# Wide attention of a four-layer transformer kernel: another order of the steps on TensorE and ScalarE, and the values' projections two at a time

## The chip, the cores and the metric

The kernel runs on one core of a Trainium2 chip. The metric is the time of one execution in device microseconds. Before the change the median of three runs is 1850.63 us (1849.74 to 1851.54); the profiled execution took 1850.84 us and its span in the profile is 1848.8 us.

## The reference, cut to what matters

Four layers, each an attention and a feed-forward part with gated residuals, over x of 32 sequences of 128 tokens and 128 features (in `wide_attention`: B = 32, S = 128). The third attention is the wide one, the only part that the change touches:

```python
xn = layernorm(x, ln_gamma, ln_beta)
q = (xn @ w_q).reshape(B, 128, 16, 64)           # 16 heads of 64
k, v = split(context @ w_kv)                     # both B x 128 x 16 x 64
attn = softmax(einsum('bqhd,bkhd->bhqk', q * 64 ** -0.5, k))
out = einsum('bhqk,bkhd->bqhd', attn, v).reshape(B, 128, 1024)
x = x + tanh(g) * (out @ w_out + b_out) * tanh(gate)
```

## The kernel before, in words

`wide_attention` works on pairs: one pair p is one sequence (b = p // 2) and 8 of its 16 heads, so there are 64 pairs, in batches of two. Every engine runs the same loop over steps t (`for t in STEPS_OF`, from -2 to 70), and in each step does one stage of several pairs: a software pipeline written by hand. The stages of a step on TensorE (PE), with their lines in the profile:

- `scores(t)`, L560: 8 matmuls of a 64-row contraction, 4 heads each into the two banks s0 and s1. They serve the row maximum alone.
- `project("k", t + 2)` and `project("q", t + 2)`, L529 with outputs of 128x128: 12 matmuls each, keys and queries of the pair two steps ahead, in fp16 halves (high and low part, three products).
- `turn_max`, L568, in even steps: the maxima of a batch transposed (bank mt).
- `scoresT(t - 3)`, L580 and L584: 32 matmuls, again of 64-row contractions, into the fixed banks 2 and 3: the transposed scores minus the maximum.
- `project_values(t)`, L529 with outputs of 128x512: 3 matmuls, the values of the pair's heads.
- `values(2(t - 4))` and `values(2(t - 4) + 1)`, L599 to L601: 24 matmuls of 65 columns, probabilities by values.
- `turn_out(t - 5)`, L609, 4 transposes, and in odd steps `project_out`, L616, 16 fp32 matmuls.

ScalarE (ACT) takes the high halves out of the banks (`high`, L663; `high_values`, L670), copies the maxima (`store_max`, L657), makes each exponential twice, to fp16 and to fp32 (`exps`, L651 and L652), copies the turned output (`store_out`, L676), and in every fourth step (t = 0, 4, ... 56) casts the inputs of the next two sequences (`stage`, L682, two casts). VectorE (DVE) takes the maxima (`row_max`, L713), the low halves (`low`, L721; `low_values`, L729), normalises (L737, L742) and adds to x (L748, L750). GpSimd (POOL) makes the low half of the exponentials (`low_half`, L785), and in every fourth step, between its two low halves of the step, the low part of the staged inputs (`stage_low`, L780, two subtractions that wait for the two casts of ScalarE):

```python
for t in STEPS_OF:
    if ok(t - ST):
        low_half(2 * (t - ST))
    if t % 4 == 0 and (t + 4) // 4 < NG:
        stage_low((t + 4) // 4)
    if ok(t - ST):
        low_half(2 * (t - ST) + 1)
```

`values(n)` waits for `plo_pool` to reach n + 1, that is for the low half n. `low_half` of a step's exponentials is used by `values` of the next step.

Six of the eight banks form a ring. `USERS` lists the banks' users of an even and an odd step in the order in which they get one; a user waits until the reader of the bank's user six places earlier is done (`bank_before`). A user that comes up in the list is thus tied to one six places ahead of it. Banks 2 and 3 are not in the ring: `scoresT` waits for both exponentials of the pair before (`exp_done`).

Of the kernel before, what the change touches and what calls it, by code (L numbers as in the profile page):

```python
# [125 lines left out]
def body(nc, A, out, B, upto, ctx):  # L126
# [309 lines left out]
    def wide_attention(l):  # L436
# [49 lines left out]
            return 0 <= p < NPAIR  # L486


        USERS = (("s0", "s1", "k", "mt", "q", "v", "p0", "p1", "ot"), ("s0", "s1", "k", "q", "v", "p0", "p1", "ot", "yt"))
        LAG = {"s0": 0, "s1": 0, "k": -AHEAD, "q": -AHEAD, "v": 0, "p0": PV, "p1": PV, "ot": TURN, "mt": MAX_T, "yt": OUT}  # L490
        RING = (0, 1, 4, 5, 6, 7)

        def turn_of(user, p):
            t = p + LAG[user]
            return 9 * t + USERS[t % 2].index(user)

        def bank(user, p):
            return PS[RING[turn_of(user, p) % 6]]
# [1 line left out]
        def bank_before(user, p):  # L500

            n = turn_of(user, p) - 6
            while n >= -9 * AHEAD:
                t, i = divmod(n, 9)
                one = USERS[t % 2][i]
                q = t - LAG[one]
                if ok(q):
                    return {"s0": ("max_done", 2 * q + 1), "s1": ("max_done", 2 * q + 2), "k": ("lo_kq", 2 * q + 1),
                            "q": ("lo_kq", 2 * q + 2), "v": ("lo_v", q + 1), "p0": ("o_done", 2 * q + 1), "p1": ("o_done", 2 * q + 2),
                            "ot": ("ot_stored", q + 1), "mt": ("mt_stored", q // 2 + 1), "yt": ("x_done", q // 2 + 1)}[one]  # L510
                n -= 6
            return None
# [6 lines left out]
        def tensor(pe):  # L519
# [21 lines left out]
                last.then_inc(s[f"{kind}p_ready"], 1)  # L541

            def project_values(p):
                ps = free("v", p)
                b, i = divmod(p, 2)
                tok = slice(128 * (b % 2), 128 * (b % 2) + 128)
                halves_product(ps[:], lambda x: c16[:, (b // 2) % 2, x, tok],
                               lambda y: w16["wv"][:, y, 512 * i:512 * i + 512]).then_inc(s["v_ready"], 1)
# [75 lines left out]
            for t in STEPS_OF:  # L624
                if ok(t):
                    scores(t)
                if ok(t + AHEAD):
                    project("k", t + AHEAD)
                if t % 2 == 0 and ok(t - MAX_T):
                    turn_max((t - MAX_T) // 2)  # L630
                if ok(t - ST):
                    scoresT(t - ST)
                if ok(t + AHEAD):
                    project("q", t + AHEAD)
                if ok(t):
                    project_values(t)
                if ok(t - PV):
                    values(2 * (t - PV))
                    values(2 * (t - PV) + 1)
                if ok(t - TURN):  # L640
                    turn_out(t - TURN)
                if t % 2 == 1 and ok(t - OUT):
                    project_out((t - OUT) // 2)


        def scalar(act):
            def exps(n):
                act.wait_ge(s["st_ready"], n + 1)
                wait(act, s["pv_done"], n - 3)
                wait(act, s["plo_pool"], n - 3)  # L650
                act.activation(Phi[:, n % 4, :], PS[2 + n % 2][:], ACT.Exp, scale=scale)  # L651
                act.activation(P32[:, n % 4, :], PS[2 + n % 2][:], ACT.Exp, scale=scale).then_inc(s["exp_done"], 1)  # L652

            def store_max(b):
                act.wait_ge(s["mt_ready"], b + 1)
                wait(act, s["st_ready"], 4 * (b - 1))
                act.copy(mT[:, b % 2, :], bank("mt", 2 * b)[:, 0:64].bitcast(FP16)).then_inc(s["mt_stored"], 1)  # L657

            def high(kind, p):
                act.wait_ge(s[f"{kind}p_ready"], p + 1)  # L660
                wait(act, s["st_ready"], 2 * (p - 7))
                src = bank(kind, p)[:].rearrange("p (c t) -> p c t", c=4)
                act.activation(half_heads(K if kind == "k" else Q, p, 0), src, ACT.Copy, scale=1.0 / W_SCALE).then_inc(s[f"hi_{kind}"], 1)  # L663

            def high_values(p):
                b, i = divmod(p, 2)
                act.wait_ge(s["v_ready"], p + 1)
                wait(act, s["pv_done"], 2 * (p - 7))
                src = bank("v", p)[:].rearrange("p (h d) -> p h d", d=dh)
                act.activation(V[b % 4][:, 0, 8 * i:8 * i + 8, 0:dh], src, ACT.Copy, scale=1.0 / W_SCALE).then_inc(s["hi_v"], 1)  # L670

            def store_out(p):
                b, i = divmod(p, 2)
                act.wait_ge(s["ot_ready"], p + 1)
                wait(act, s["yt_ready"], b - 1)
                act.copy(oT[:, b % 2, 4 * i:4 * i + 4, :], bank("ot", p)[:].rearrange("p (c t) -> p c t", c=4)).then_inc(s["ot_stored"], 1)  # L676

            def stage(g):
                wait(act, s["v_ready"], 4 * (g - 1))
                wait(act, s["qp_ready"], 4 * (g - 1))  # L680
                for dst, src in ((c16, ctxT), (x16g, xnT)):
                    act.copy(dst[:, g % 2, 0, :], src[:, 256 * g:256 * g + 256]).then_inc(s["in_hi"], 1)  # L682

            stage(0)
            act.wait_ge(s["row_ready"], 1)
            act.copy(bias_row, PS[2][:, 0:128]).then_inc(s["row_set"], 1)
            for t in STEPS_OF:
                if ok(t + AHEAD):
                    high("k", t + AHEAD)
                if t % 2 == 0 and ok(t - MAX_T):  # L690
                    store_max((t - MAX_T) // 2)
                if ok(t - ST):
                    exps(2 * (t - ST))
                if ok(t + AHEAD):
                    high("q", t + AHEAD)
                if ok(t):
                    high_values(t)
                if ok(t - ST):
                    exps(2 * (t - ST) + 1)
                if ok(t - TURN):  # L700
                    store_out(t - TURN)
                if t % 4 == 0 and (t + 4) // 4 < NG:
                    stage((t + 4) // 4)


        def vector(dve):
# [17 lines left out]
            def low_values(p):  # L724
                b, i = divmod(p, 2)
                dve.wait_ge(s["hi_v"], p + 1)
                src = bank("v", p)[:].rearrange("p (h d) -> p h d", d=dh)
                hi, lo = (V[b % 4][:, x, 8 * i:8 * i + 8, 0:dh] for x in range(2))
                dve.scalar_tensor_tensor(lo, src, 1.0 / W_SCALE, hi, ALU.mult, ALU.subtract).then_inc(s["lo_v"], 1)  # L729

# [30 lines left out]
            for t in STEPS_OF:  # L761
# [5 lines left out]
                if ok(t + AHEAD):  # L767
                    low("k", t + AHEAD)
                    low("q", t + AHEAD)
                if ok(t):  # L770
                    low_values(t)
                if ok(t - PV):
                    normalise(2 * (t - PV))
                    normalise(2 * (t - PV) + 1)
# [1600 lines left out]
```

## Time and profile before

| | |
|---|---|
| median of 3 runs | 1850.63 us |
| the profiled execution, its time | 1850.84 us |
| its span in the profile | 1848.8 us |
| share of the span: PE, DVE, ACT, POOL | 80%, 64%, 63%, 52% |
| granted TensorE clock, mean | 0.885 of full |
| wide attention, first projection to last addition | 953.9 to 1337.7 us |
| in it, scores of step 6 to scores of step 62 | 989.05 to 1308.52 us |

The profile is of one execution. An engine's busy time is the union of its instructions' durations; matmuls are pipelined, so one lasts about 0.22 us in the trace while the next starts 0.03 to 0.06 us later: how long a group of matmuls takes is read from the start of the group to the start of the next. On ScalarE and VectorE instructions that follow without a wait overlap too. The rest of the kernel (the other three attentions, the feed-forward parts) is not touched.

### The profile page before, as it was taken

The numbers are of one execution on the slowest core, as the hardware profiler recorded it, in microseconds if no ns is written. First come the engines' busy times: TensorE is split into PE (matmuls) and PEld (weight loads), VectorE is DVE, ScalarE is ACT, GpSimd is POOL, SyncE is SP. The second block draws the span as 40 slices with busy tenths as digits, with TensorE's granted clock in tenths as the row PEclk, the third lists the DMA queues.
The fourth block names the chain that finished last, engine by engine and source line by source line (L and its number), as shares of the span: only waits on it lengthen the run. The fifth ranks groups of instructions, "written<-read, shape, count | busy, mean of one in ns | idle before, by whom it ended". The sixth has DMA issues, their size and how long they took to land. (4 is left out here: it accounts for less than half of the span.)

```text
span 1848.8 us, 50176 instructions
## 1 busy us (share of the span) xinstructions
PE 1476.3 (80%) x17632; PEld 1032.3 (56%) x17647; DVE 1188.5 (64%) x2804; ACT 1167.2 (63%) x2291; POOL 968.9 (52%) x934
## 2 busy tenths in 40 slices
PE   4698997599975999579649999999865599945886
PEld 2366664355543666335337888888722366634664
DVE  4466764677765877466667777777545587756332
ACT  3366677455554999567657777777553499962432
POOL 3366676144444889435544444444412488964553
PEclk7899997699986999579869999999967699955999
DMA  5322220000003332010000000000002333131110
GB/s 149 81 61 62 64 60 9 6 1 1 1 14 87 96 96 60 1 46 1 5 1 3 2 3 3 3 3 3 2 7 104 90 95 94 45 92 33 43 51 16
DMA packets 75666, 73.58 MB, mean 40 GB/s; under 512 B 10580, under 2 KB 69434, under 8 KB 75204
## 3 DMA queue, kind: packets, MB, share of 16 engines
q1 hardware_dynamic: 72340, 64.50, 12.1%
q0 software_dynamic: 3120, 6.30, 1.2%
q8 instruction: 132, 2.16, 0.5%
q14 instruction: 74, 0.61, 0.1%
HBM read 40.23 MB, written 25.62 MB: 36 GB/s over the span
## 5 line engine op out<-in xcount | busy, mean ns | idle before, releaser
L1213 POOL TENSOR_TENSOR work<-work 128x512 f16<-128x512 f32 x384 | 435.3, 1161 | 151.5 <-ACT work L1051 143.7
L1125 DVE TENSOR_REDUCE work<-bank 128x4 f16<-128x512 f32 x384 | 257.3, 690 | 67.2 <-PE bank L970 64.8
L1050 ACT ACTIVATE work<-bank 128x512 f16<-128x512 f32 x384 | 242.9, 633 | 86.6 <-PE bank L982 80.0
L1051 ACT ACTIVATE work<-bank 128x512 f32<-128x512 f32 x384 | 243.8, 635 | 0.0
L785 POOL TENSOR_TENSOR work<-work 128x512 f16<-128x512 f32 x128 | 147.8, 1160 | 177.4 <-ACT work L652 176.2
L1633 POOL TENSOR_TENSOR work<-work 128x512 f16<-128x512 f32 x112 | 129.8, 1161 | 188.8 <-ACT work L1627 187.7
L1571 PE MATMUL bank<-xnT,stacks 128*128 128x512 f16 x744 | 189.1, 384 | 6.8 <-DVE work L1645 4.0
L970 PE MATMUL bank<-stacks 128*128 128x512 f16 x384 | 149.6, 392 | 31.2 <-DMA stacks<-in_k_rows 21.2
L997 PE MATMUL bank<-stacks,work 128*128 128x9 f16 x1536 | 152.5, 168 | 8.7 <-POOL work L1213 6.7
L354 POOL TENSOR_TENSOR ln_small<-ln_small,minus_half 128x4 f32<-128x4 f32 x72 | 73.6, 1023 | 148.7 <-DVE ln_small L323 148.7
L982 PE MATMUL bank<-work,stacks 128*128 128x128 f16 x1536 | 150.7, 221 | 1.0 <-ACT work L1051 0.4
L999 PE MATMUL bank<-stacks,work 128*128 128x9 f16 x1536 | 151.4, 167 | 0.0
L998 PE MATMUL bank<-stacks,work 128*128 128x9 f16 x1536 | 151.4, 167 | 0.0
L982 PEld LDWEIGHTS bank<-work,stacks 128*128 128x128 f16 x1536 | 113.6, 98 | 66.2 <-ACT work L1051 12.8
L997 PEld LDWEIGHTS bank<-stacks,work 128*128 128x128 f16 x1536 | 131.7, 96 | 30.6 <-issue 24.9
L1620 ACT ACTIVATE work<-bank 128x512 f32<-128x512 f32 x160 | 95.5, 598 | 83.1 <-PE bank L1571 82.7
L1571 PEld LDWEIGHTS bank<-xnT,stacks 128*128 128x128 f16 x744 | 100.9, 138 | 72.2 <-DVE work L1645 10.0
L369 PE MATMUL bank<-ident_f,work 128*128 128x128 f32 x256 | 70.2, 431 | 85.8 <-ACT work L380 64.6
L998 PEld LDWEIGHTS bank<-stacks,work 128*128 128x128 f16 x1536 | 125.0, 96 | 19.3 <-issue 18.6
L1571 PE MATMUL bank<-work,stacks 128*128 128x512 f16 x480 | 127.9, 379 | 9.0 <-ACT work L1615 4.1
L1655 DVE TENSOR_TENSOR work<-work,bank 128x512 f32<-128x512 f32 x152 | 104.2, 686 | 33.1 <-ACT work L1620 22.8
L721 DVE SCALAR_TENSOR_TENSOR stacks<-bank,stacks 128x512 f16<-128x512 f32 x128 | 87.6, 685 | 58.4 <-ACT stacks L663 58.1
(283 smaller groups left out, 3907.5 us busy)
## 6 DMA issues: line engine op xcount, KB each, us to landing
heads<-work SPq DMA_DIRECT2D x144, 128.0 KB, 2.4
stacks<-heads SPq DMA_DIRECT2D x192, 96.0 KB
work<-ctxT SPq DMA_DIRECT2D x24, 256.0 KB, 3.5
X<-in_x SPq DMA_DIRECT2D x4, 512.0 KB, 6.7
stacks<-in_ctx SPq DMA_DIRECT2D x4, 512.0 KB, 6.3
W_ffn<-in_F_up SPq DMA_DIRECT2D x1, 2048.0 KB, 7.6
W_ffn<-in_F_down SPq DMA_DIRECT2D x1, 2048.0 KB, 11.7
rows<-X SPq DMA_DIRECT2D x1, 2048.0 KB, 8.8
```

Source lines behind the costliest of these rows:

```text
L785: pool.tensor_tensor(Plo[:, n % 4, :], P32[:, n % 4, :], Phi[:, n % 4, :], ALU.subtract).then_inc(s["plo_pool"], 1)
L970: pe.matmul(ps[:].rearrange("p (h k) -> p h k", h=4), Q[par][:, quad, tok], K[par][:, quad, :, tok], start=not masked, stop=True, skip_gro ...
L982: last = pe.matmul(ps[:, 128 * j:128 * j + 128], K[par][:, quad, j, tok], Q_max[:, bp, quad, :], start=not masked, stop=True, skip_group_c ...
L997: pe.matmul(dst, hi, V[par][:, kk, 0, h, :], start=True, stop=False, skip_group_check=True)
L998: pe.matmul(dst, hi, V[par][:, kk, 1, h, :], start=False, stop=False, skip_group_check=True)
L999: last = pe.matmul(dst, lo, V[par][:, kk, 0, h, :], start=False, stop=True, skip_group_check=True)
L1050: act.activation(Phi[:, quad, :], ps[:], ACT.Exp, scale=scale)
L1051: act.activation(P32[:, quad, :], ps[:], ACT.Exp, scale=scale).then_inc(s["exp_done"], 1)
L1125: dve.tensor_reduce(dst, PS[quad % 2][:].rearrange("p (h k) -> p h k", h=4), AX, ALU.max).then_inc(s["max_done"], 1)
L1213: pool.tensor_tensor(Plo[:, quad, :], P32[:, quad, :], Phi[:, quad, :], ALU.subtract).then_inc(s["plo_pool"], 1)
L1571: last = pe.matmul(dst, a(x), b(y), start=(start and i == 0), stop=(stop and i == 2))
L1633: eng.tensor_tensor(hid16[:, t % NH, 1, :], hid[:, t % 3, :], hid16[:, t % NH, 0, :], ALU.subtract).then_inc(lo_dve if lo_on_dve[t] else l ...
```

## The change

On TensorE `scoresT` comes directly behind `scores`, ahead of the keys' projection; the values of pairs t and t + 1 are both projected in even steps, and none in odd ones. On ScalarE the first exponentials come first in the step, then the keys' and queries' high halves, then the copy of the maxima, then the values of pair t; the values of pair t + 1 come behind the second exponentials. VectorE makes both low halves of the values in even steps. The ring of banks gets a user "w" (the values of odd pairs, with lag -1), so that an even step has ten users and an odd one eight. POOL's program is not changed, and no instruction is added or removed.

```diff
--- before.py
+++ after.py
@@ -486,13 +486,14 @@
             return 0 <= p < NPAIR
 
 
-        USERS = (("s0", "s1", "k", "mt", "q", "v", "p0", "p1", "ot"), ("s0", "s1", "k", "q", "v", "p0", "p1", "ot", "yt"))
-        LAG = {"s0": 0, "s1": 0, "k": -AHEAD, "q": -AHEAD, "v": 0, "p0": PV, "p1": PV, "ot": TURN, "mt": MAX_T, "yt": OUT}
+        USERS = ("s0", "s1", "k", "mt", "q", "v", "w", "p0", "p1", "ot"), ("s0", "s1", "k", "q", "p0", "p1", "ot", "yt")
+        LAG = {"s0": 0, "s1": 0, "k": -AHEAD, "q": -AHEAD, "v": 0, "w": -1, "p0": PV, "p1": PV, "ot": TURN, "mt": MAX_T, "yt": OUT}
+        ORDER = [(i, user) for i in range(2) for user in USERS[i]]
         RING = (0, 1, 4, 5, 6, 7)
 
         def turn_of(user, p):
             t = p + LAG[user]
-            return 9 * t + USERS[t % 2].index(user)
+            return 18 * (t // 2) + ORDER.index((t % 2, user))
 
         def bank(user, p):
             return PS[RING[turn_of(user, p) % 6]]
@@ -501,12 +502,11 @@
 
             n = turn_of(user, p) - 6
             while n >= -9 * AHEAD:
-                t, i = divmod(n, 9)
-                one = USERS[t % 2][i]
-                q = t - LAG[one]
+                odd, one = ORDER[n % 18]
+                q = 2 * (n // 18) + odd - LAG[one]
                 if ok(q):
                     return {"s0": ("max_done", 2 * q + 1), "s1": ("max_done", 2 * q + 2), "k": ("lo_kq", 2 * q + 1),
-                            "q": ("lo_kq", 2 * q + 2), "v": ("lo_v", q + 1), "p0": ("o_done", 2 * q + 1), "p1": ("o_done", 2 * q + 2),
+                            "q": ("lo_kq", 2 * q + 2), "v": ("lo_v", q + 1), "w": ("lo_v", q + 1), "p0": ("o_done", 2 * q + 1), "p1": ("o_done", 2 * q + 2),
                             "ot": ("ot_stored", q + 1), "mt": ("mt_stored", q // 2 + 1), "yt": ("x_done", q // 2 + 1)}[one]
                 n -= 6
             return None
@@ -541,7 +541,7 @@
                 last.then_inc(s[f"{kind}p_ready"], 1)
 
             def project_values(p):
-                ps = free("v", p)
+                ps = free("vw"[p % 2], p)
                 b, i = divmod(p, 2)
                 tok = slice(128 * (b % 2), 128 * (b % 2) + 128)
                 halves_product(ps[:], lambda x: c16[:, (b // 2) % 2, x, tok],
@@ -624,16 +624,17 @@
             for t in STEPS_OF:
                 if ok(t):
                     scores(t)
+                if ok(t - ST):
+                    scoresT(t - ST)
                 if ok(t + AHEAD):
                     project("k", t + AHEAD)
                 if t % 2 == 0 and ok(t - MAX_T):
                     turn_max((t - MAX_T) // 2)
-                if ok(t - ST):
-                    scoresT(t - ST)
                 if ok(t + AHEAD):
                     project("q", t + AHEAD)
-                if ok(t):
+                if t % 2 == 0 and ok(t):
                     project_values(t)
+                    project_values(t + 1)
                 if ok(t - PV):
                     values(2 * (t - PV))
                     values(2 * (t - PV) + 1)
@@ -666,7 +667,7 @@
                 b, i = divmod(p, 2)
                 act.wait_ge(s["v_ready"], p + 1)
                 wait(act, s["pv_done"], 2 * (p - 7))
-                src = bank("v", p)[:].rearrange("p (h d) -> p h d", d=dh)
+                src = bank("vw"[p % 2], p)[:].rearrange("p (h d) -> p h d", d=dh)
                 act.activation(V[b % 4][:, 0, 8 * i:8 * i + 8, 0:dh], src, ACT.Copy, scale=1.0 / W_SCALE).then_inc(s["hi_v"], 1)
 
             def store_out(p):
@@ -685,18 +686,19 @@
             act.wait_ge(s["row_ready"], 1)
             act.copy(bias_row, PS[2][:, 0:128]).then_inc(s["row_set"], 1)
             for t in STEPS_OF:
-                if ok(t + AHEAD):
-                    high("k", t + AHEAD)
-                if t % 2 == 0 and ok(t - MAX_T):
-                    store_max((t - MAX_T) // 2)
                 if ok(t - ST):
                     exps(2 * (t - ST))
                 if ok(t + AHEAD):
+                    high("k", t + AHEAD)
                     high("q", t + AHEAD)
-                if ok(t):
+                if t % 2 == 0 and ok(t - MAX_T):
+                    store_max((t - MAX_T) // 2)
+                if t % 2 == 0 and ok(t):
                     high_values(t)
                 if ok(t - ST):
                     exps(2 * (t - ST) + 1)
+                if t % 2 == 0 and ok(t):
+                    high_values(t + 1)
                 if ok(t - TURN):
                     store_out(t - TURN)
                 if t % 4 == 0 and (t + 4) // 4 < NG:
@@ -724,7 +726,7 @@
             def low_values(p):
                 b, i = divmod(p, 2)
                 dve.wait_ge(s["hi_v"], p + 1)
-                src = bank("v", p)[:].rearrange("p (h d) -> p h d", d=dh)
+                src = bank("vw"[p % 2], p)[:].rearrange("p (h d) -> p h d", d=dh)
                 hi, lo = (V[b % 4][:, x, 8 * i:8 * i + 8, 0:dh] for x in range(2))
                 dve.scalar_tensor_tensor(lo, src, 1.0 / W_SCALE, hi, ALU.mult, ALU.subtract).then_inc(s["lo_v"], 1)
 
@@ -767,8 +769,9 @@
                 if ok(t + AHEAD):
                     low("k", t + AHEAD)
                     low("q", t + AHEAD)
-                if ok(t):
+                if t % 2 == 0 and ok(t):
                     low_values(t)
+                    low_values(t + 1)
                 if ok(t - PV):
                     normalise(2 * (t - PV))
                     normalise(2 * (t - PV) + 1)
```

On TensorE, an even step in the steady part, up to the values' products (L529 with 128x128 is a projection of keys or queries, with 128x512 one of values; on TensorE the change has the same line numbers). Before:

```order
L560 MATMUL bank<-stacks 128x128 [waits att_lo_v,att_lo_kq]
L529 MATMUL bank<-work,W_ffn 128x128 [waits att_in_lo,att_o_done]
L568 MATMUL bank<-ident_h,work 128x128 [waits att_o_done,att_max_done]
L580 MATMUL bank<-stacks 128x128 [waits att_mt_stored,att_exp_done]
L584 MATMUL bank<-work,max_rows 128x128 x2
L529 MATMUL bank<-work,W_ffn 128x128 [waits att_in_lo,att_ot_stored]
L529 MATMUL bank<-W_ffn,work 128x512 [waits att_x_done]
L599 MATMUL bank<-stacks,work 128x65 [waits att_lo_v,att_max_done,att_plo_pool,att_exp_done]
```

And with the change, the same step on TensorE:

```order
L560 MATMUL bank<-stacks 128x128 [waits att_lo_kq]
L580 MATMUL bank<-stacks 128x128 [waits att_mt_stored,att_exp_done]
L584 MATMUL bank<-work,max_rows 128x128 x2
L529 MATMUL bank<-work,W_ffn 128x128 [waits att_in_lo,att_o_done]
L568 MATMUL bank<-ident_h,work 128x128 [waits att_o_done,att_max_done]
L529 MATMUL bank<-work,W_ffn 128x128 [waits att_in_lo,att_ot_stored]
L529 MATMUL bank<-W_ffn,work 128x512 [waits att_x_done]
L529 MATMUL bank<-W_ffn,work 128x512 [waits att_max_done]
L599 MATMUL bank<-stacks,work 128x65 [waits att_lo_v,att_max_done,att_plo_pool,att_exp_done]
```

The transposed scores moved past the keys' projection and the turn of the maxima, and a second group of 128x512 stands in front of the values' products.

The odd step that follows, with the change, on TensorE from its scores to its first values' product:

```order
L560 MATMUL bank<-stacks 128x128 [waits att_lo_v,att_lo_kq]
L580 MATMUL bank<-stacks 128x128 [waits att_mt_stored,att_exp_done]
L584 MATMUL bank<-work,max_rows 128x128 x2
L529 MATMUL bank<-work,W_ffn 128x128 [waits att_in_lo,att_lo_v]
L529 MATMUL bank<-work,W_ffn 128x128 [waits att_in_lo,att_o_done]
L599 MATMUL bank<-stacks,work 128x65 [waits att_lo_v,att_o_done,att_plo_pool,att_exp_done]
```

The keys' projection there waits for `lo_v`, the low half of the values of pair t + 1, and the values' products follow the queries' projection directly.

On ScalarE, an even step with the casts of the next inputs. Before:

```order
L663 ACTIVATE stacks<-bank 128x512 [waits att_st_ready,att_kp_ready]
L657 COPY work<-bank 128x128 [waits att_st_ready,att_mt_ready]
L651 ACTIVATE work<-bank 128x512 [waits att_plo_pool,att_pv_done,att_st_ready]
L652 ACTIVATE work<-bank 128x512
L663 ACTIVATE stacks<-bank 128x512 [waits att_st_ready,att_qp_ready]
L670 ACTIVATE stacks<-bank 128x8x64 [waits att_pv_done,att_v_ready]
L651 ACTIVATE work<-bank 128x512 [waits att_plo_pool,att_pv_done,att_st_ready]
L652 ACTIVATE work<-bank 128x512
L676 COPY W_ffn<-bank 128x512 [waits att_yt_ready,att_ot_ready]
L682 CAST work<-ctxT 128x256 [waits att_qp_ready,att_v_ready]
L682 CAST work<-xnT 128x256
```

With the change (lines are one higher from here on):

```order
L652 ACTIVATE work<-bank 128x512 [waits att_plo_pool,att_pv_done,att_st_ready]
L653 ACTIVATE work<-bank 128x512
L664 ACTIVATE stacks<-bank 128x512 [waits att_st_ready,att_kp_ready]
L664 ACTIVATE stacks<-bank 128x512 [waits att_st_ready,att_qp_ready]
L658 COPY work<-bank 128x128 [waits att_st_ready,att_mt_ready]
L671 ACTIVATE stacks<-bank 128x8x64 [waits att_pv_done,att_v_ready]
L652 ACTIVATE work<-bank 128x512 [waits att_plo_pool,att_pv_done,att_st_ready]
L653 ACTIVATE work<-bank 128x512
L671 ACTIVATE stacks<-bank 128x8x64 [waits att_pv_done,att_v_ready]
L677 COPY W_ffn<-bank 128x512 [waits att_yt_ready,att_ot_ready]
L683 CAST work<-ctxT 128x256 [waits att_qp_ready,att_v_ready]
L683 CAST work<-xnT 128x256
```

The even step has one more activation in front of the two casts.

## Rows read from the trace of the kernel before

**Rows 1.** Stretches: us, busy time of each engine, granted clock (PEclk), DMA share, GB/s

```profile
989.05:1308.52 319.47, 318.45 (x5796) 271.10 (x5797) 246.55 (x561) 242.13 (x504) 146.85 (x139) 1.00 0.01 3
...
1148.85:1153.64 4.79, 4.79 (x98) 3.96 (x98) 3.29 (x7) 3.28 (x8) 1.16 (x1) 1.00 0.02 5
1153.64:1160.26 6.62, 6.59 (x113) 5.73 (x113) 5.51 (x14) 5.12 (x11) 3.47 (x3) 1.00 0.01 2
```

**Rows 2.** TensorE in order of time, one even step: start us, us, line, op

```profile
1146.50 0.63 PE L609 MATMUL bank<-ident_f,work 128*128 128x128 f32 x4
1146.97 1.95 PE L616 MATMUL bank<-W_att,W_ffn 128*128 128x128 f32 x16
1148.85 0.40 PE L560 MATMUL bank<-stacks 64*128 64x128 f16 x8
1149.18 0.84 PE L529 MATMUL bank<-work,W_ffn 128*128 128x128 f16 x12
1149.86 0.22 PE L568 MATMUL bank<-ident_h,work 128*128 128x128 f16 x1
1150.01 0.34 PE L580 MATMUL bank<-stacks 64*128 64x128 f16 x6
...
1150.86 0.22 PE L584 MATMUL bank<-work,max_rows 64*128 64x128 f16 x2
1151.01 0.84 PE L529 MATMUL bank<-work,W_ffn 128*128 128x128 f16 x12
1151.69 0.81 PE L529 MATMUL bank<-W_ffn,work 128*128 128x512 f16 x3
...
1153.07 0.64 PE L609 MATMUL bank<-ident_f,work 128*128 128x128 f32 x4
1153.64 0.40 PE L560 MATMUL bank<-stacks 64*128 64x128 f16 x8
1154.07 0.84 PE L529 MATMUL bank<-work,W_ffn 128*128 128x128 f16 x12
```

**Rows 3.** VectorE in order of time, the values' low half of that even step

```profile
1153.33 0.68 DVE L729 SCALAR_TENSOR_TENSOR stacks<-bank,stacks 128x512 f16<-128x512 f32 x1
```

**Rows 4.** ScalarE in order of time, that even step

```profile
1150.06 0.60 ACT L663 ACTIVATE stacks<-bank 128x512 f16<-128x512 f32 x1 [2.00 <-PE bank L529]
...
1151.12 0.60 ACT L651 ACTIVATE work<-bank 128x512 f16<-128x512 f32 x1 [0.30 <-PE bank L584]
1151.61 0.59 ACT L652 ACTIVATE work<-bank 128x512 f32<-128x512 f32 x1
```

**Rows 5.** ScalarE, the casts behind the even step that began at 1137.45

```profile
1143.06 0.47 ACT L682 CAST work<-ctxT 128x256 f16<-128x256 f32 x1
1143.36 0.47 ACT L682 CAST work<-xnT 128x256 f16<-128x256 f32 x1
```

**Rows 6.** POOL in order of time, the same step and the next

```profile
1143.61 0.67 POOL L780 TENSOR_TENSOR work<-ctxT,work 128x256 f16<-128x256 f32 x1 [1.58 <-ACT work L682]
1144.23 0.67 POOL L780 TENSOR_TENSOR work<-xnT,work 128x256 f16<-128x256 f32 x1
1144.86 2.27 POOL L785 TENSOR_TENSOR work<-work 128x512 f16<-128x512 f32 x2
```

**Rows 7.** TensorE, first matmul of the second values' product of that odd step

```profile
1146.13 0.19 PE L599 MATMUL bank<-stacks,work 128*128 128x65 f16 x1
```

**Rows 8.** The pipeline's filling, all engines: scores of steps 2 and 4, exponentials of step 3

```profile
967.72 0.40 PE L560 MATMUL bank<-stacks 64*128 64x128 f16 x8 [1.51 <-DVE stacks L729]
...
973.18 1.28 ACT L651 ACT_TABLE_LOAD   x1
...
974.48 0.60 ACT L651 ACTIVATE work<-bank 128x512 f16<-128x512 f32 x1
...
977.52 0.40 PE L560 MATMUL bank<-stacks 64*128 64x128 f16 x8 [2.57 <-DVE stacks L729]
```

**Rows 9.** Stretch of step 4's first part: same columns as rows 1

```profile
977.50:982.00 4.50, 4.47 (x66) 4.00 (x67) 1.98 (x3) 1.86 (x5) 1.16 (x1) 0.62 0.00 0
```

## The prediction

> **What bounds the kernel now.** I read the page first, for the stretch that the change touches, then the stretches, the chain of one even and one odd step on each engine, and the waits there. Wide attention lies between 953.9 and 1337.7 us. From the scores of step 6 to those of step 62, 56 steps, TensorE is busy for 318.45 of 319.47 us at full clock; DVE, ACT and POOL have 246.55, 242.13 and 146.85 us [rows 1]. So TensorE bounds it, and a batch (an even and an odd step) takes 319.47 / 28 = 11.41 us: 4.79 and 6.62. But a busy TensorE is not one at its peak, so the next view is its order of time: the start of each group of matmuls to the start of the next [rows 2]. Twelve matmuls of 128 columns take 0.68 us in front of another 128-row group (1149.18 to 1149.86). A single transpose in front of a 64-row group takes 0.15 (1149.86 to 1150.01), and the last two 64-row matmuls in front of a 128-row one take 0.15 (1150.86 to 1151.01), though matmuls of either kind start 0.03 to 0.06 us apart inside a group. So each passage between 64-row and 128-row matmuls costs about 0.10 us, and passages between groups of the same kind next to nothing, waits or not. A batch has eight: into and out of `scores`, into and out of `scoresT`, twice. One real stall is left: the odd step's keys start at 1154.07, 0.43 after their scores where the even step needs 0.33, and VectorE's low half of the values, which holds their bank, ends at 1154.01 [rows 2, 3]: 0.10 us a batch.
>
> **The change on TensorE.** No work is added, so the sum is of passages and stalls. With `scoresT` directly behind `scores` both 64-row groups are one, and four of eight passages go: 4 x 0.10 = 0.40 us a batch, if a wait alone between two 64-row groups costs nothing (no row shows that pair; bounds 0, as between the 128-row groups, and 0.10, as at each change of kind; I take 0, the likeness being of kind). The bank of the odd step's keys is now held by the second values' projection. Written out, from the starts of groups in rows 2 and times within the step: even, scores 0, scoresT 0.23, keys 1.23, maxima 1.91, queries 1.97, values 2.65 and 3.30, products 3.95, turn 4.68, end 5.25. Odd: scores 0, scoresT 0.23, keys 1.23, queries 1.91, products 2.59, turn 3.32, output projection 3.79, end 5.67. A batch is 10.92 us in place of 11.41 if nothing waits. Over 28 batches 28 x 0.49 = 13.7 us.
>
> **Who has to keep up.** ScalarE's instructions of 512 columns start 0.48 us apart, the first exponential starts 1.10 after `scoresT` begins, a high half 0.04 after its matmuls end [rows 2, 4]. In the new even step: exponentials 1.33 and 1.82, keys 2.30, queries 2.84 (they come at 2.81), maxima 3.32, values 3.57, exponentials 4.05 and 4.53, second values 5.01, output copy 5.49. The exponentials end at 5.17, and the odd step's `scoresT` wants banks 2 and 3 at 5.48: hidden by 0.3. The second values' high half ends at 5.63, VectorE's low half of 0.68 at 6.33 [rows 3], and the odd step's keys want the bank at 5.25 + 1.23 = 6.48: hidden by about 0.1, so the old stall of 0.10 goes too, narrowly. VectorE then normalises at 6.3 to 7.4 and takes the odd step's maxima until 8.6; the queries there want the first normalised bank (free at 6.9) at 7.16, the output projection wants a maxima bank at 9.04. Hidden.
>
> **What is late next: POOL in every fourth step.** There ScalarE makes two casts behind its output copy, and POOL's in-order program puts the second low half of the exponentials behind its two subtractions, which wait for these casts. Before, in the step that begins at 1137.45, the casts start at 1143.06 and 1143.36 [rows 5], 5.61 into it; the subtractions at 1143.61 and 1144.23, the low half at 1144.86, ended by 1146.02 as half of the 2.27 us pair [rows 6]; and TensorE needs it at 1146.13, for the second values' product of the odd step [rows 7]: 8.68 into the step, with a tenth to spare. With the change ScalarE has one more activation in front, though it begins earlier: casts at 5.96, subtractions at 6.51 and 7.13, the low half at 7.76, done at 8.92, seen at 8.98. TensorE, with no values' projection in the odd step, wants it at 5.25 + 2.59 + 0.36 = 8.20. It waits 0.78 us. The steps with casts are 0, 4, ... 56; from 8 on these are 13: 13 x 0.78 = 10.1 us given back, three quarters of the gain. The wait has no effect on the next even step but to start it later, since all else is then early.
>
> **The filling of the pipeline.** ScalarE loads the table of the exponentials in step 3, at 973.18 for 1.28 us, behind the keys' high half, and the first exponential starts at 974.48; all that follows is late, and the scores of step 4 wait 2.57 us for VectorE, until 977.52 [rows 8]. The clock then falls: 0.62 of full over the 4.5 us from 977.5, half speed for most of it, or 0.38 x 4.5 = 1.7 us lost [rows 9]. With the exponentials first, the load begins at about 971.6 behind step 2's values, while TensorE makes the first transposed scores (972.1 to 973.1). Walking on with the same durations: exponential 973.2, keys and queries 974.2 and 974.7, VectorE's last low half to 976.1, scores of step 4 at 976.3; step 5 at 981.3, with a wait for POOL of 0.4 in it; step 6 at 986.2 in place of 989.05: 2.8 us gained. This takes full clock in step 4: TensorE's pause is 1.8 us, nearer to the one of 1.5 ahead of step 2, behind which the clock stayed up, than to 2.6 [rows 8]. If the clock falls here too, the 1.7 us stay lost, and the gain is 1.1.
> The Trainium skill (ScalarE: Activation LUTs, "What ACT_TABLE_LOAD costs") adds a drain of about 1380 ns to a load of about 1283; by it the first exponential would come some 1.1 us later and the filling's gain would be 1.7. The row here has 1.28 and the exponential right behind it, and I go by the row.
> In the emptying, steps 62 to 70, the second values of step 62 are added there and gone from step 63, and the waits are for the chain from exponentials to output, which keeps its length: 0.
>
> **Sum.** -13.7 + 10.1 - 2.8 = -6.4 us. Against the profiled execution's 1850.84 that is 1844.4; the median of the runs is 0.2 lower, so 1844.2. A measurement of this kernel can tell about 0.2% from no change, 3.7 us: faster is below 1846.9, slower above 1854.3.
>
> **The rivals.**
> *The clock falls in step 4 all the same.* For it: the pause is longer than any that the clock survived. 1844.2 + 1.7 = 1845.9.
> *The passage does not go away.* The step from `scores` to `scoresT` still costs 0.10, by the wait between them or by the change of outputs' banks: the batch is 11.12, the gain 28 x 0.29 = 8.1, the wait for POOL 0.68 (TensorE is later by 0.2 at the product, ScalarE by 0.1), 8.8 in all, the filling 2.6: 1848.7. That is the change not doing what it says, and within 0.2%. Against it: twelve matmuls in front of a wait and another 128-row group take the same 0.68 as without one [rows 2].
> The Trainium skill (TensorEngine Tiling (Array Packing), "Key Properties") says that changing the tiling mode, not just the tile, drains TensorE. By that rule two neighbouring 64-row groups have no drain between them, which speaks against this rival.
> *POOL's wait is not there*, as ScalarE or POOL gets through the even step earlier than my walk: 1844.2 - 10.1 = 1834.1. Against it: POOL's four durations are the rows' own, and before it had a tenth to spare.
> *Slower: ScalarE's chain of the even step is the bound.* In ten activations in a row each waits for another engine's result; if these end d later than I have them, the keys of every odd step wait d - 0.1 for the second values' bank, and POOL is d later still in the steps with casts. The cost is 13 x (0.78 + d) + 15 x (d - 0.1) against 13.7 + 2.8: it decides from d = 0.28, and with d = 0.5 it costs 16.6 + 6.0 = 22.6, 6.1 us more than the gain of 16.5: 1850.6 + 6.1 = 1856.7. For it: bank after bank has a margin of only 0.1 to 0.3 us. Against: the pitch of 0.48 on ScalarE holds across waits that are already met, and it has idle time [rows 1, 4].
>
> **Chances.** Forecast as above 0.52 (with the wait for POOL between 0.5 and 1.1 us, 1841 to 1848); clock falls 0.14; passage stays 0.16; no wait for POOL 0.06; ScalarE bounds 0.12. Faster: nearly all of the forecast, most of the second case and the fourth, 0.66. Same: the third case and the rest, 0.22. Slower: 0.12. The range runs from 1838, short of the fourth case, to 1853, above the third; left out are the fourth and fifth, 0.18. The likeliest case alone is 1841 to 1848.
>
> **What would show it.** On TensorE, `scoresT` starts 0.23 us behind `scores` and the keys 1.23; at 0.33 the passage stayed. Between steps 6 and 62 two batches take 21.84 + 0.78 = 22.6 us in place of 22.8, with the even step at 5.25 and odd steps of 5.67 and 6.45 in turn; the waits list some 0.7 us, 13 times, of TensorE at L599 for POOL at the low half. The table load starts near 971.6, step 4 near 976.3. The prediction is wrong if TensorE's largest new wait is for VectorE's low half of the values, if the odd steps are alike, or if anything outside wide attention moves by over 1 us.

## The result

The changed kernel takes 1843.07 us (median of 6 runs, 1840.51 to 1846.23), the kernel before 1851.41 us beside it (6 runs): the ratio is 0.9956, with a 95% interval of 0.9942 to 0.9970, so 8 us faster, between 5.6 and 10.7. The forecast was 1844.2 us, 6.4 us faster. The profiled execution of the changed kernel took 1841.21 us with a span of 1839.2 us, 9.6 us less than the span before.

Where the 9.6 us lie, from the starts of scores and the last addition to x in both profiles:

| stretch | before, us | after, us | difference |
|---|---|---|---|
| up to the scores of step 0 | 960.14 | 961.24 | +1.1 |
| step 0 to step 6 | 28.91 | 25.91 | -3.0 |
| step 6 to step 62 (28 batches) | 319.47 | 314.43 | -5.0 |
| step 62 to the last addition | 28.88 | 29.72 | +0.8 |
| the rest of the kernel | 511.4 | 507.9 | -3.5 |

Wide attention itself, from its first scores on, gains 7.2 us. The stretches of the profile after: the steady part, which answers to the first of [rows 1]; an even step, the odd step behind it with a wait, and the next even step; the emptying; and the feed-forward part behind wide attention. The columns are those of rows 1.

```profile
987.15:1301.58 314.43, 306.66 (x5796) 271.69 (x5796) 246.69 (x561) 238.73 (x503) 145.87 (x139) 1.00 0.01 3
1133.11:1138.33 5.22, 5.22 (x100) 4.24 (x100) 3.66 (x7) 3.90 (x9) 1.16 (x1) 1.00 0.01 3
1138.33:1144.75 6.42, 5.82 (x110) 5.50 (x110) 5.13 (x13) 4.96 (x11) 4.66 (x5) 1.00 0.02 4
1144.75:1149.97 5.22, 5.22 (x100) 4.24 (x100) 3.67 (x7) 3.90 (x9) 1.24 (x2) 1.00 0.02 3
1301.58:1331.30 29.72, 24.98 (x421) 22.06 (x420) 12.73 (x38) 15.41 (x31) 11.44 (x10) 0.94 0.01 2
1331.30:1406.50 75.20, 42.45 (x112) 20.63 (x112) 40.68 (x107) 30.86 (x57) 9.54 (x16) 0.77 0.02 4
```

TensorE is no longer busy without a break: 306.66 of 314.43 us. The 7.8 us of idle time are in the odd steps behind the casts. TensorE in order of time in such a batch, to set beside [rows 2, 7]:

```profile
1133.11 0.40 PE L560 MATMUL bank<-stacks 64*128 64x128 f16 x8
1133.35 0.33 PE L580 MATMUL bank<-stacks 64*128 64x128 f16 x6
...
1134.33 0.84 PE L529 MATMUL bank<-work,W_ffn 128*128 128x128 f16 x12
1135.02 0.22 PE L568 MATMUL bank<-ident_h,work 128*128 128x128 f16 x1
1135.07 0.83 PE L529 MATMUL bank<-work,W_ffn 128*128 128x128 f16 x12
1135.74 1.46 PE L529 MATMUL bank<-W_ffn,work 128*128 128x512 f16 x6
...
1138.33 0.40 PE L560 MATMUL bank<-stacks 64*128 64x128 f16 x8
...
1141.23 0.20 PE L601 MATMUL bank<-stacks,work 128*128 128x65 f16 x1
1142.03 0.19 PE L599 MATMUL bank<-stacks,work 128*128 128x65 f16 x1 [0.60 <-issue]
```

The transposed scores start 0.24 us behind the scores and the keys 1.22: between scores and transposed scores nothing is lost. The second product of the odd step follows its predecessor by 0.80 us where 0.03 is the rule. What it waited for is on POOL, in order of time, with the casts of ScalarE that release POOL:

```profile
1138.98 0.46 ACT L683 CAST work<-ctxT 128x256 f16<-128x256 f32 x1
1139.29 0.46 ACT L683 CAST work<-xnT 128x256 f16<-128x256 f32 x1
```

```profile
1139.52 0.67 POOL L783 TENSOR_TENSOR work<-ctxT,work 128x256 f16<-128x256 f32 x1 [2.76 <-ACT work L683]
1140.15 0.67 POOL L783 TENSOR_TENSOR work<-xnT,work 128x256 f16<-128x256 f32 x1
1140.78 3.40 POOL L788 TENSOR_TENSOR work<-work 128x512 f16<-128x512 f32 x3
```

The first low half of the three in the last row ends near 1141.94, and TensorE goes on at 1142.03. The profile names "issue" as the releaser; that it is POOL is read from these times, and the first experiment tests it. Of the waits in the steady part TensorE has these, each 13 times, once for every step with casts:

```profile
PEld bank L599 <- issue: 9.0, 13, 0.7
PE bank L599 <- issue: 7.8, 13, 0.6
```

### The profile page after: what moved, and what is told of

It reads as the page before. It is cut to its first block and busy times, and to the rows that moved or that the text cites. A ratio compares the mean times of both kernels' runs of the same rounds, so it can differ in the third digit from the quotient of the medians.

```text
span 1839.2 us, 50175 instructions
## 1 busy us (share of the span) xinstructions
PE 1457.4 (79%) x17632; PEld 1030.9 (56%) x17647; DVE 1188.2 (65%) x2804; ACT 1163.6 (63%) x2291; POOL 968.0 (53%) x934
## 5 line engine op out<-in xcount | busy, mean ns | idle before, releaser
L1053 ACT ACTIVATE work<-bank 128x512 f16<-128x512 f32 x384 | 242.9, 633 | 85.9 <-PE bank L985 81.3
L652 ACT ACTIVATE work<-bank 128x512 f16<-128x512 f32 x128 | 77.0, 602 | 79.0 <-PE bank L584 78.9
```

What stands on the lines that cost most here:

```text
L1053: act.activation(Phi[:, quad, :], ps[:], ACT.Exp, scale=scale)
```

## The experiments

All run on one core. The most precise measure is the length of the stretch from the scores of step 6 to those of step 62 in each profile: two profiles of the changed kernel gave 314.43 and 314.46, two of experiment 1's kernel 304.59 both times.

**1. POOL's order mended.** The changed kernel, with the second low half ahead of the subtractions:

```diff
                 if ok(t - ST):
                     low_half(2 * (t - ST))
+                if ok(t - ST):
+                    low_half(2 * (t - ST) + 1)
                 if t % 4 == 0 and (t + 4) // 4 < NG:
                     stage_low((t + 4) // 4)
-                if ok(t - ST):
-                    low_half(2 * (t - ST) + 1)
```

> The changed kernel with one edit on POOL: in the steps with casts, the second low half of the exponentials ahead of the two subtractions of the inputs. Theory (POOL's in-order program is what gives most of the gain back): the wait of about 0.77 us at the second values' product in 13 odd steps is gone, all odd steps take 5.63 us, from the scores of step 6 to those of step 62 it is 28 x 10.85 = 303.8 us in place of 314.4, and the time is about 1833 us. Rival (the wait there is for ScalarE's exponentials or a bank, not for POOL's order): the stretch stays at 314 us and the time at 1843.

Measured: 1836.35 us, ratio 0.9924 (0.9907 to 0.9940) to the kernel before. The stretch is 304.59 us, with TensorE busy in all of it, and odd steps of 5.65 and 5.66 without exception:

```profile
988.70:1293.29 304.59, 304.59 (x5797) 270.84 (x5798) 246.91 (x561) 237.21 (x503) 147.51 (x139) 1.00 0.01 3
```

The low half now comes first, and the subtractions start as it ends, 1.26 us behind its start; in the steady part nobody waits for them:

```profile
1135.26 1.15 POOL L788 TENSOR_TENSOR work<-work 128x512 f16<-128x512 f32 x1 [1.50 <-ACT work L653]
1136.52 0.67 POOL L783 TENSOR_TENSOR work<-ctxT,work 128x256 f16<-128x256 f32 x1
```

The wait was POOL's order, and it cost 314.43 - 304.59 = 9.8 us, 0.76 in each of 13 steps. The time fell by less than the forecast of this experiment (1833). Experiment 10 comes back to that, and so does the part on the rest of the kernel further down.

**2. The same edit on the kernel before.**

> The kernel before with the same edit on POOL. Theory (before, the low half came a tenth of a microsecond ahead of its need): no change, stretch of 319.5 us, 1851 us. Rival (POOL's order cost something before too, or its subtractions are now late for the projections two steps later): a stretch 1 us or more away from 319.5.

Measured: 1851.06 us, ratio 0.9997 (0.9987 to 1.0007), stretch 319.48 us. No change: the order on POOL costs nothing until TensorE needs the low half earlier.

**3. The values' pairing alone.** The changed kernel with TensorE's and ScalarE's other moves taken back:

```diff
 # TensorE
-                if ok(t - ST):
-                    scoresT(t - ST)
                 if ok(t + AHEAD):
                     project("k", t + AHEAD)
...
+                if ok(t - ST):
+                    scoresT(t - ST)
 # ScalarE
+                if ok(t + AHEAD):
+                    high("k", t + AHEAD)
+                if t % 2 == 0 and ok(t - MAX_T):
+                    store_max((t - MAX_T) // 2)
                 if ok(t - ST):
                     exps(2 * (t - ST))
                 if ok(t + AHEAD):
-                    high("k", t + AHEAD)
                     high("q", t + AHEAD)
-                if t % 2 == 0 and ok(t - MAX_T):
-                    store_max((t - MAX_T) // 2)
```

> The changed kernel with transposed scores and the exponentials put back where they were before: only the values' projections in even steps are left of the change. Theory: the second values' low half comes 6.5 us into the even step (ScalarE is later by the place of its exponentials), the keys of the odd step want the bank at 5.8, so each odd step waits about 0.7 us for VectorE at its keys; a batch takes 12.0 to 12.1 us, the stretch 337 us, the time about 1869 us, and POOL is not waited for. Rival (pairing the values evens out the steps and is the gain): a batch below 11.41 us.

Measured: 1869.45 us, ratio 1.0102 (1.0086 to 1.0119). The stretch is 339.57 us, steps of 5.43 and 6.69. Pairing alone loses 20.1 us there, where the walk through ScalarE's and VectorE's instructions had put it and by a little more than it gave (339.57 against 337): the odd step's keys wait for the second values' low half (L732 here).

```profile
1153.79 0.40 PE L560 MATMUL bank<-stacks 64*128 64x128 f16 x8
1154.94 0.84 PE L529 MATMUL bank<-work,W_ffn 128*128 128x128 f16 x12 [0.75 <-DVE stacks L732]
```

**4. The transposed scores alone.** The kernel before with `scoresT` behind `scores` and the first exponentials first on ScalarE, as in the change; one values' projection in each step:

```diff
 # TensorE
+                if ok(t - ST):
+                    scoresT(t - ST)
                 if ok(t + AHEAD):
                     project("k", t + AHEAD)
...
-                if ok(t - ST):
-                    scoresT(t - ST)
 # ScalarE
+                if ok(t - ST):
+                    exps(2 * (t - ST))
                 if ok(t + AHEAD):
                     high("k", t + AHEAD)
+                    high("q", t + AHEAD)
...
```

> The kernel before with transposed scores directly behind scores and the exponentials first on ScalarE, the values projected one in each step as before. Theory: four passages of 0.10 us and the stall of 0.10 go, but the even step is only 4.6 us long, and the odd step's transposed scores wait about 0.4 us for the second exponentials (bank 2 or 3); a batch takes about 11.3 us, the stretch 316 us, POOL is not waited for, and with some 3 us gained in the filling the time is about 1845 us. Rival (the passages are all there is, and the pairing of the values is only there for the banks): 10.85 to 10.9 us a batch, and about 1834 us.

Measured: 1837.87 us, ratio 0.9931 (0.9915 to 0.9948). The stretch is 313.6 us, steps of 4.57 and 6.63. The wait is the expected one, for the second exponentials (L652 here) at the transposed scores of the odd steps, 0.3 and not 0.4 us:

```profile
PEld bank L580 <- ACT work L652: 8.7, 27, 0.3
```

So this half of the change alone is worth as much in the steady part as the whole of it (313.6 against 314.4): without pairing there is a wait of 0.3 us in every batch, with it one of 0.8 in every second. In the whole time it is worth more. The forecast of this experiment, 1845 us, was 7 too high, and the median lies 5.2 us below that of the full change, though the two 95% intervals of the ratio just touch (0.9915 to 0.9948, and 0.9942 to 0.9970). In the profiles it is 3.5 us, of which 2.4 are the emptying of the pipeline: 27.29 us here, 29.72 with the change. So with POOL's order as it was, the pairing of the values gained nothing that can be seen.

**5. A passage put back.** Experiment 1's kernel, in even steps with the transpose of the maxima between scores and transposed scores, and the bank's user moved along with it:

```diff
-        USERS = ("s0", "s1", "k", "mt", "q", "v", "w", "p0", "p1", "ot"), ...
+        USERS = ("s0", "s1", "mt", "k", "q", "v", "w", "p0", "p1", "ot"), ...
...
+                if t % 2 == 0 and ok(t - MAX_T):
+                    turn_max((t - MAX_T) // 2)
                 if ok(t - ST):
                     scoresT(t - ST)
                 if ok(t + AHEAD):
                     project("k", t + AHEAD)
-                if t % 2 == 0 and ok(t - MAX_T):
-                    turn_max((t - MAX_T) // 2)
```

> The kernel with POOL's order mended (first experiment) and one more edit: in even steps the transpose of the maxima, a single 128-row matmul, stands between scores and transposed scores. Theory (each passage between 64-row and 128-row matmuls costs 0.10 us whatever is done in between): the even step has two passages more, a batch takes 0.2 us more, the stretch from step 6 to step 62 28 x 0.2 = 5.6 us more than 304.6, so 310.2, and the time some 5 us more. Rival (what went away was something else in the old order, such as the waits in front of the groups): the stretch stays within 1 us of 304.6.

Measured: 1838.74 us against 1836.35 and 1833.89 for the kernel without the edit (experiments 1 and 10), and a stretch of 310.72 us, 6.1 more. The even step takes 5.43 in place of 5.22, and it shows at the two passages: scores to maxima 0.33 (0.24 to the transposed scores in the change), and 0.16 for one transpose.

```profile
1120.81 0.40 PE L560 MATMUL bank<-stacks 64*128 64x128 f16 x8
1121.14 0.23 PE L568 MATMUL bank<-ident_h,work 128*128 128x128 f16 x1
1121.30 0.34 PE L580 MATMUL bank<-stacks 64*128 64x128 f16 x6
```

Nobody waits there, and no work was added: each passage between 64-row and 128-row matmuls costs 6.1 / 56 = 0.11 us. The median rises by only 2.4 to 4.9 us, as the part behind wide attention, not edited, is 4.6 us shorter than in experiment 1's profile (507.9 us against 512.5).

**6. The table of the exponentials early.** The kernel before with one added activation ahead of the loop; its result, in 8 spare columns, is not used:

```diff
+        spare = work.take([8], F32)
...
             stage(0)
+            act.activation(spare, ident[:, 0:8], ACT.Exp)
             act.wait_ge(s["row_ready"], 1)
```

> The kernel before with one added instruction: a first exponential of 8 columns on ScalarE ahead of the loop, so that the table is loaded while the pipeline has not begun. Theory (the gain in the filling comes from the table load, which the change put behind TensorE's first transposed scores): from the scores of step 3 to those of step 4 it is about 5 us in place of 6.39, the clock stays up in step 4, and steps 0 to 6 take 25.5 to 26.5 us in place of 28.9, as with the change. Rival (the filling gains by the exponentials' and the transposed scores' place, not by the load): steps 0 to 6 take over 27.5 us.

Measured: 1847.96 us, ratio 0.9975 (0.9965 to 0.9985). Steps 0 to 6 take 26.61 us, against 28.91 before and 25.91 with the change; step 3 takes 5.48 for 6.39, step 4 4.71 for 6.05. The load lies ahead of the loop, 1.28 us as in [rows 8]:

```profile
954.89 0.40 ACT L683 CAST work<-xnT 128x256 f16<-128x256 f32 x1
955.30 1.28 ACT L686 ACT_TABLE_LOAD   x1
956.60 0.21 ACT L686 ACTIVATE work<-ident_f 128x8 f32<-128x8 f32 x1
```

The number lies just outside the theory's 25.5 to 26.5, and far from the rival's 27.5: the load explains 2.3 of the 3.0 us, and the rest belongs to the moved transposed scores and exponentials (experiment 4, with these and without pairing, takes 25.81). Taking 1.28 us out gives 2.3, as the scores of step 4 now wait 1.65 us and not 2.57, and the granted clock stays at 1.00 in that step, where it was 0.72 on average before.

**7. No pairing, two waits mended.** Experiment 4's kernel, POOL's edit of experiment 1, and on ScalarE the second exponentials ahead of the values:

```diff
-                if ok(t):
-                    high_values(t)
                 if ok(t - ST):
                     exps(2 * (t - ST) + 1)
+                if ok(t):
+                    high_values(t)
```

> The kernel with transposed scores behind scores and the values projected one in each step (fourth experiment), and two edits more: the second exponentials ahead of the values' high half on ScalarE, and POOL's low half ahead of its subtractions. Theory (the wait of 0.33 us there was for the second exponentials, and nothing else binds): even steps of 4.58, odd ones of 6.29, batch 10.87, stretch 304.5 us as in the first experiment, so the pairing of the values is not needed. Rival (then VectorE's low half of the values is late for the odd step's keys, which only the pairing avoids): odd steps above 6.4, stretch above 308.

Measured: 1838.93 us, ratio 0.9930 (0.9914 to 0.9947); stretch 306.09 us, steps of 4.57 and 6.36. It falls between: the wait for the exponentials is gone, but the rival's is there in small, 0.07 us an odd step beyond the forecast.

```profile
PEld bank L529 <- DVE stacks L728: 4.4, 28, 0.2
```

So with both waits mended the pairing is still worth 1.5 us in the steady part (306.09 against 304.59). The filling takes 28.2 us here, 2.4 more than in experiment 4, and gains little. In step 3 the values' high half, now behind the second exponentials, comes later; VectorE's low half waits for it, and the scores of step 4 for VectorE. In this kernel:

```profile
975.71 0.69 DVE L728 SCALAR_TENSOR_TENSOR stacks<-bank,stacks 128x512 f16<-128x512 f32 x1 [0.67 <-ACT stacks L670]
976.55 0.40 PE L560 MATMUL bank<-stacks 64*128 64x128 f16 x8 [2.33 <-DVE stacks L728]
```

The same scores in experiment 4:

```profile
976.74 0.40 PE L560 MATMUL bank<-stacks 64*128 64x128 f16 x8 [1.57 <-DVE stacks L728]
```

Step 3 is 0.8 us longer for it (5.72 against 4.95). Step 4 is 1.4 longer (5.75 against 4.35), at a mean granted clock of 0.70 against 1.00.

**8. The changed kernel again.**

> The changed kernel once more, unedited, for another profile. Theory (in the rest of the kernel the time differs from execution to execution by where the clock falls, not by the change): the steps 0 to 6 and 6 to 62 take 25.9 and 314.4 us within 0.2, while the time behind the last addition of wide attention, 507.9 us in the first profile of it and 511.4 in that of before, lies anywhere from 507 to 513. Rival (the change itself shortens what comes behind it): again 507.9 within 0.5.

Measured, in one run: 1839.21 us. Steps 0 to 6 take 25.92 and 6 to 62 314.46 us, as in the first profile. Behind the last addition it is 507.5 us: close to the 507.9 of the first, so it speaks for the rival rather than for the theory.

**9. Experiments 1 and 6 together.** The edits of both, on the changed kernel.

> The first experiment's kernel (POOL's order mended) and the early exponential of the sixth together. Theory (with the change the table load already lies beside TensorE's work, but for 0.24 us of it): steps 0 to 6 take 25.4 to 25.9 us, at most 0.5 less than 25.92, the stretch 304.6, and the time is that of the first experiment within noise, about 1836 us. Rival (the load still costs its 1.28 us there): steps 0 to 6 take 24.7 us or less.

Measured: 1834.06 us, ratio 0.9906 (0.9889 to 0.9922). Steps 0 to 6 take 25.92 us, to the hundredth as without it: with the change the load is hidden whole. ScalarE now stands idle for 1.54 us where it loaded:

```profile
973.64 0.60 ACT L653 ACTIVATE work<-bank 128x512 f16<-128x512 f32 x1 [1.54 <-PE bank L585]
```

**10. Experiment 1 again.**

> The first experiment's kernel again, unedited. Theory (what lies behind wide attention takes one of two lengths, by where the clock falls in the feed-forward part that follows, in each execution by itself): steps 0 to 6 and 6 to 62 again 25.9 and 304.6 within 0.2, the time behind the last addition anywhere from 507 to 513 (512.5 in its first profile), and the median again about 1836 us. Rival (each program has its own length there): 512.5 again within 0.5.

Measured: 1833.89 us, ratio 0.9908 (0.9892 to 0.9925). Steps 0 to 6 and 6 to 62 take 25.92 and 304.59 us, as before. Behind the last addition it is 512.6 us, where the first profile of this kernel had 512.5, and experiment 9 has 512.8: my theory of a length drawn anew in each execution falls. What does vary without an edit is what comes ahead of wide attention: its first scores stood at 962.78 in one and at 959.71 in the other.

The fastest version is that of experiments 1 and 10, ahead of both kernels; experiment 9's does not differ from it beyond the noise.

## Why the prediction was right

**TensorE's passages: right, slightly low.** I had 0.40 us for four passages and 0.10 for the stall, 10.92 us a batch. The batch without a wait is 304.59 / 28 = 10.88. Experiment 5 gives 0.11 for a passage, by itself. The rival that the passage stays is out: 0.24 from scores to transposed scores, where it would be 0.33. The Trainium skill's rule (TensorEngine Tiling (Array Packing), "Key Properties") that a change of the tiling mode drains TensorE agrees with the trace: 64-row to 64-row costs nothing, and a single 128-row transpose between the two costs 0.2 us.

**The steady part's sum: 3.6 forecast, 5.0 measured.** The wait for POOL was foreseen in its place, count and size: 0.78 us, 13 times, 10.1 in all, against 0.76 and 9.8. The rest is the batch, 0.53 shorter and not 0.49. Each is a few hundredths off, but the gain is a difference of two sums of 10 to 15 us and so misses by more in its own terms.

**The filling: right.** 2.8 forecast, 3.0 measured; the clock stayed up in step 4 (4.96 us from step 4 to 5, at a granted clock of 1.00). The load began at 972.67, 11.43 us behind the first scores, as my 971.6 was (11.5); scores of step 4 came 16.00 behind them, where I had 16.2. TensorE's pause ahead of step 4 was 1.61 us, where I had 1.8. The Trainium skill adds a drain of about 1380 ns to the load (ScalarE: Activation LUTs, "What ACT_TABLE_LOAD costs"). It is not seen in this case: in experiment 6 the load starts 0.01 us behind the cast ahead of it, and the exponential 1.30 us after the load does.

**The emptying: wrong.** I had 0 and it lost 0.8. Step 62 is 0.65 longer by the second values' projection; I took it that step 63 would be shorter by the same. But there TensorE waits for VectorE's normalisation, which stands behind the second values' low half:

```profile
1307.88 0.42 DVE L744 TENSOR_TENSOR work<-bank,work 128x256 f32<-128x256 f32 x1
```

```profile
1308.44 0.19 PE L599 MATMUL bank<-stacks,work 128*128 128x65 f16 x1 [1.00 <-DVE work L744]
```

The clock is not the reason: it was 0.94 in the emptying of both kernels, and with both at 1.00 there are still 0.9 us between experiment 6 without pairing (27.23) and experiment 1 with it (28.11).

**The rest of the kernel: wrong.** I wrote that nothing outside wide attention would move by over 1 us, and named it as a sign of being wrong. Ahead of it the profiles differ by 1.1, which also happens without an edit (experiments 1 and 10). Behind it the kernel is 3.5 us shorter, and that came again in experiment 8. The larger part of it, 2.4 us, is in the feed-forward part that follows: in its first 75 to 78 us the granted clock is 0.77, and before it was 0.74:

```profile
1337.40:1415.00 77.60, 45.67 (x110) 21.30 (x111) 40.26 (x106) 30.86 (x57) 9.55 (x16) 0.74 0.02 4
```

The same work (x57 on ScalarE, 30.86 us in both) is done in 2.4 us less. In the twelve profiles the length behind wide attention goes with the time that wide attention takes from its first scores to its last addition:

| first scores to last addition, us | kernels | behind it, us |
|---|---|---|
| 358.6 | experiments 1, 9, 10 | 512.5 to 512.8 |
| 363.7 | experiment 7 | 511.2 |
| 366.7 to 373.3 | the change, experiments 4, 5, 6, 8 | 507.5 to 508.2 |
| 377.2 | before, experiment 2 | 511.3 to 511.4 |
| 397.4 | experiment 3 | 507.7 |

The moment by itself does not decide: experiments 1 and 10 end wide attention 3.1 us apart and have the same length behind it. So a change of wide attention's length is given back or added to by up to 5 us in the part behind it. It is why experiment 1's median lies only 6.7 us below that of the changed kernel: in the profiles the steady part and the emptying gain 11.4 us, and the part behind loses 4.6. That the clock does it is read from the granted clock alone; no run moved the start of that part and nothing else.

**The other rivals.** The slower one, with ScalarE's chain as the bound, is out: no wait for VectorE's low half of the values is listed in the steady part, though the margin was small; experiment 3 shows the same wait at 0.75 us an odd step when that chain is a little longer. That POOL's wait is not there is out. The total came out near partly by luck. In wide attention 7.2 us were forecast as 6.4: the steady part gained 1.4 us more than its sum, and the emptying, which I had at nothing, took 0.8 of that back. The 2.4 us of the rest, in the profiles, were not forecast, and are within what the runs' interval leaves open.

## What to carry to other kernels

On TensorE, groups of half-height contractions belong next to each other: a passage costs a tenth of a microsecond each way and hides in a busy share of 99.7%. When the bottleneck engine gets faster, walk the in-order programs of the others in the step where they do something extra: a low half behind two subtractions that nobody was waiting for gave back two thirds of the steady gain. And try each half of a change alone: here the transposed scores' place without the pairing did at least as well as both together, until POOL's order was mended. And what lies behind the changed part is to be measured too, where the clock is not steady.

## What the runs showed that I had not expected

The length of untouched code behind the change repeats to 0.4 us for the same program, and differs by up to 5 us between programs that differ in wide attention alone (507.5 to 512.8 us). The emptying has the same trait: 29.72 us at a granted clock of 0.94 in the changed kernel, 28.11 in experiment 1 at 1.00, with no edit in it but POOL's:

```profile
1293.29:1321.40 28.11, 23.34 (x421) 20.42 (x420) 12.75 (x38) 15.41 (x31) 11.44 (x10) 1.00 0.01 2
```
